# Another load order and another instruction order in the first third of a two-image attention and mixture-of-experts kernel

## What was changed

The first piece of the small operands (identity, layernorm columns, `wq`, `off_w1`) is loaded ahead of image 1's pixels instead of behind them. VectorE normalises image 0, and one half of its channel layout, before it takes image 1's statistics. The 11 zero products at the start of TensorE's list stand behind image 0's queries, and image 0's `offsets` behind those. ScalarE has image 0's offsets and positions before image 1's normalisation and both query copies, loses one explicit table load there (it comes back behind `logit(0, 0)`), and has `offset_gelu(1)` and `offset_tanh(0)` ahead of `bias_h1(0)`. GpSimd's list changes in `bias_last_weights`, `slot_embeds_norm(0)` and `biased(1)`. All lists, and the ring with them, are in another order up to the first expert products; no instruction's shape changes. The ring's order, and the late parts of the lists, are left out here:

```diff
...
@@ -316,8 +315,8 @@
             @block.sync
             def _(sp):
                 sp.dma_start(xs[:, 0:TILES], x[0].rearrange("t p d -> p t d")).then_inc(g.x_loaded, 16)
+                sp.dma_start(cols[:, 0:FOR_QUERIES], small[:, 0:FOR_QUERIES]).then_inc(g.early, 16)
                 sp.dma_start(xs[:, TILES:TT], x[1].rearrange("t p d -> p t d")).then_inc(g.x1_loaded, 16)
-                sp.dma_start(cols[:, 0:FOR_QUERIES], small[:, 0:FOR_QUERIES]).then_inc(g.early, 16)
                 sp.dma_start(cols[:, BIAS_AT:FOR_BIAS], small[:, BIAS_AT:FOR_BIAS]).then_inc(g.for_bias, 16)
                 for column, name in ((b2_col, "cpb_b2"), (w3_col, "cpb_w3")):
                     lo, hi = COLS[name]
@@ -437,14 +436,15 @@
                 norm_rstd(0)
                 norm_rstd(1)
                 bias_weights()
+                bias_last_weights()
                 offset_products()
                 spread_positions(0)
-                bias_last_weights()
                 spread_positions(1)
                 spread_positions(2)
                 spread_positions(3)
+                slot_embeds_norm(0)
                 biased(0)
-                slot_embeds_norm(0)
+                biased(1)
                 slot_embeds_scale(0)
                 slot_embeds_norm(1)
                 slot_embeds_scale(1)
@@ -452,7 +452,6 @@
                 pool.wait_ge(g.p_xn_ready, TILES)
                 w1_low(0)
                 w1_low(1)
-                biased(1)
                 hidden_low(0, 0)
                 hidden_low(0, 1)
                 hidden_low(0, 2)
...
@@ -835,58 +834,58 @@
                 statistics(0)
                 variance(0)
+                normed(0)
+                normed_half(0, 1)
                 statistics(1)
                 variance(1)
-                normed(0)
-                normed(1)
-                normed_half(0, 1)
                 offset_products()
                 offset_sums(0)
+                normed(1)
+                key_positions(0)
                 bias_weights()
                 offsets(0)
-                key_positions(0)
+                positions(0)
                 offset_sums(1)
-                positions(0)
-                offsets(1)
                 bias_h1(0)
                 grid(0)
+                offsets(1)
+                key_positions(1)
                 bias_h2(0)
-                key_positions(1)
                 hats(0)
                 overlaps(0)
-                weights(0)
                 bias_h2(1)
                 positions(1)
-                own_samples(0)
+                weights(0)
                 bias_h2(2)
                 grid(1)
+                own_samples(0)
...
@@ -1183,56 +1182,56 @@
                     copy(se_p[0][:, d, half * BANK:(half + 1) * BANK], ring_bank("seT", 0, n)[:],
                          scale=col("gamma_slot")[:, d:d + 1]).then_inc(g.se_hi_done, 1)
-                load_table(ACT.Gelu, 0)
-                load_table(ACT.Gelu, 1)
                 normed(0, 0)
+                offset_gelu(0)
+                offset_tanh_by_group(0)
+                position_log(0)
                 normed(1, 0, 1)
                 queries(0)
                 queries(1)
-                offset_gelu(0)
-                offset_tanh_by_group(0)
-                position_log(0)
+                load_table(ACT.Gelu, 1)
+                slot_embeds_square(0, 1)
                 offset_gelu(1)
-                tokens(0)
+                offset_tanh(0)
                 bias_h1(0)
                 offset_tanh_by_group(1)
-                offset_tanh(0)
-                slot_embeds_square(0, 1)
                 distances(0)
                 bias_h1(1)
+                slot_embeds_square(2, 3)
+                bias_h1(2)
                 position_log(1)
-                bias_h1(2)
+                bias_h1(3)
+                tokens(0)
                 offset_tanh(1)
-                bias_h1(3)
-                slot_embeds_square(2, 3)
+                slot_embeds_square(4, 5)
+                bias_h1(4)
+                tokens(1)
+                distances(1)
                 keys_values(0)
                 bias_rows_out(0)
-                bias_h1(4)
-                distances(1)
-                slot_embeds_square(4, 5)
+                slot_embeds_square(6, 7)
                 bias_h1(5)
-                tokens(1)
                 bias_rows_out(1)
-                slot_embeds_square(6, 7)
...
```

More of the change, by code:

```diff
@@ L132 @@
 RING_USES = (
[L133 to L146, removed]
+    _of(1, "chan", 0) + _of(1, "q", 0) + _of(0, "offsets", 0) + _of(1, "grp", 0) + _of(0, "tokens", 0) + _of(1, "offsets", 0)
@@ new lines @@
+    + _of(1, "tokens", 0) + _of(0, "last", 0) + _of(0, "samples", 0) + _of(0, "kv", 0) + _of(0, "sim", 0) + _of(0, "last", 1)
+    + _of(0, "lastT", 0, 1) + _of(0, "seT", 0) + _of(0, "pv", 0) + _of(0, "proj", 0) + _of(1, "samples", 0) + _of(1, "kv", 0)
+    + _of(0, "last", 2) + _of(0, "seT", 1, 2) + _of(0, "xnT", 0) + _of(0, "last", 3) + _of(0, "seT", 3) + _of(1, "sim", 0)
+    + _of(0, "logit", 0, 1, 2) + _of(0, "logitT", 0, 1) + _of(0, "lastT", 2) + _of(0, "logit", 3) + _of(0, "lastT", 3)
+    + _of(0, "disp", 0) + _of(0, "logitT", 2, 3) + _of(0, "disp", 1) + _of(0, "comb", 0) + _of(0, "up", 0, 1, 2, 3)
@@ new lines @@
+    + _of(1, "pv", 0) + _of(0, "disp", 2) + _of(0, "up", 4) + _of(0, "disp", 3) + _of(1, "proj", 0) + _of(0, "up", 5, 6)
+    + _of(0, "comb", 1, 2) + _of(0, "up", 7, 8) + _of(1, "xnT", 0) + _of(0, "up", 9) + _of(0, "comb", 3) + _of(0, "up", 10)
+    + _of(1, "logit", 0) + _of(0, "up", 11) + _of(1, "logit", 1) + _of(0, "up", 12, 13) + _of(1, "logit", 2, 3)
+    + _of(1, "logitT", 0, 1, 2) + _of(1, "z", 0, 1) + _of(1, "logitT", 3) + _of(0, "up", 14, 15) + _of(1, "z", 2, 3)
+    + _of(1, "disp", 0, 1, 2, 3) + _of(1, "up", 0, 1, 2, 3) + _of(1, "comb", 0) + _of(0, "out", 0) + _of(1, "up", 4, 5)
@@ L147 @@
+    + _of(0, "out", 1) + _of(1, "comb", 1) + _of(1, "up", 6, 7) + _of(1, "comb", 2) + _of(1, "up", 8, 9, 10)
+    + _of(1, "comb", 3) + _of(1, "up", 11, 12, 13, 14, 15) + _of(1, "out", 0, 1))
 RING_BANKS = 4
@@ L837, in _ @@
                 variance(0)
+                normed(0)
+                normed_half(0, 1)
                 statistics(1)
                 variance(1)
-                normed(0)
-                normed(1)
-                normed_half(0, 1)
                 offset_products()
                 offset_sums(0)
+                normed(1)
+                key_positions(0)
                 bias_weights()
                 offsets(0)
-                key_positions(0)
+                positions(0)
                 offset_sums(1)
-                positions(0)
-                offsets(1)
                 bias_h1(0)
                 grid(0)
+                offsets(1)
+                key_positions(1)
                 bias_h2(0)
-                key_positions(1)
                 hats(0)
                 overlaps(0)
-                weights(0)
                 bias_h2(1)
                 positions(1)
-                own_samples(0)
+                weights(0)
                 bias_h2(2)
                 grid(1)
+                own_samples(0)
                 bias_h2(3)
+                bias_h2(4)
+                hats(1)
                 scores(0)
-                hats(1)
                 overlaps(1)
                 bias_sum(0)
-                weights(1)
-                bias_h2(4)
-                own_samples(1)
                 bias_sum(1)
@@ L875, in _ @@
                 slot_embeds_low(0)
+                weights(1)
                 bias_h2(6)
                 residual(0)
+                own_samples(1)
                 prep_norm(0)
-                scores(1)
                 prep_scale(0)
-                bias_sum(2)
                 bias_h2(7)
                 slot_embeds_low(1)
+                slot_embeds_low(2)
                 prep_normT(0)
-                slot_embeds_low(2)
+                scores(1)
                 slot_embeds_low(3)
@@ L889, in _ @@
                 col_maxima(0, 0)
+                bias_sum(2)
                 col_maxima(0, 1)
@@ L1191, in _ @@
                 queries(1)
-                offset_gelu(0)
-                offset_tanh_by_group(0)
-                position_log(0)
+                load_table(ACT.Gelu, 1)
+                slot_embeds_square(0, 1)
                 offset_gelu(1)
-                tokens(0)
+                offset_tanh(0)
                 bias_h1(0)
                 offset_tanh_by_group(1)
-                offset_tanh(0)
-                slot_embeds_square(0, 1)
                 distances(0)
                 bias_h1(1)
+                slot_embeds_square(2, 3)
+                bias_h1(2)
                 position_log(1)
-                bias_h1(2)
+                bias_h1(3)
+                tokens(0)
                 offset_tanh(1)
-                bias_h1(3)
-                slot_embeds_square(2, 3)
+                slot_embeds_square(4, 5)
+                bias_h1(4)
```

(71 more changed lines are left out.)

## The computation

```python
# attention, per window (8 groups = heads, 4 keys)
q       = wq @ layernorm(layernorm(x))
offsets = tanh(off_w2 @ gelu(conv6x6_stride4(q) + off_b1)) * 4
kv      = bilinear_sample(xn, grid + offsets)            # k = wk @ kv, v = wv @ kv
pos     = query_grid - key_grid(offsets)
bias    = relu(relu(sign(pos)*log1p(|pos|) @ cpb_w1 + b1) @ cpb_w2 + b2) @ cpb_w3
x       = x + out_w @ (softmax(q.k/4 + bias) @ v) + out_b
# experts (8 experts x 128 slots)
xn, se  = rmsnorm(layernorm(x)) * gamma_x, rmsnorm(slot_embeds) * gamma_slot
logits  = xn @ se.T
slots   = softmax(logits, tokens).T @ xn
out     = x + softmax(logits, slots) @ (gelu(slots @ w1) @ w2)
```

## The kernel as it stood

| | before |
|---|---|
| median of 3 runs | 193.49 us (192.09 to 194.15) |
| profiled execution: its time, its span | 192.1 us, 190.3 us |
| spans of the 8 cores | 188.4 to 190.3 us |
| TensorE (PE) busy | 182.1 us, 96% of the span |
| VectorE (DVE) / ScalarE (ACT) / GpSimd (POOL) busy | 98.7 / 95.4 / 74.2 us |
| PE share of the chain that ended last | 84% |
| `L1347` (`keep_clock`), 24 of its 32 products | 8.6 us |

### Profiler output for the unedited kernel

How to read it: one execution, slowest core, us unless ns; L and a number is a source line. 1 busy time by engine, 2 the same in 40 slices (tenths; PEclk the granted TensorE clock), 3 DMA queues, 4 the chain that set the end, 5 groups by cost and what they waited for, 6 DMA issues and landing times.

```text
span 190.3 us, 3079 instructions; the slowest of 8 cores (188.4 to 190.3 us)
## 1 busy us (share of the span) xinstructions
PE 182.1 (96%) x1150; PEld 148.5 (78%) x1150; DVE 98.7 (52%) x212; ACT 95.4 (50%) x188; POOL 74.2 (39%) x75
## 2 busy tenths in 40 slices
PE   6688999998999999999999999999999999999994
PEld 5446345455688789898988988898989998998994
DVE  2659886649678872592644394426411502421361
ACT  3149898779638964474042659736311332212330
POOL 2354139972920034554572004222500852462500
PEclk9969999999999999999999999999999999999999
DMA  6698100000042000000000000000010000000001
GB/s 128 173 284 268 56 5 2 0 3 0 0 148 76 0 0 0 5 0 0 0 5 0 2 0 0 3 0 0 0 31 0 28 3 0 0 0 3 0 0 55
DMA packets 4350, 6.08 MB, mean 32 GB/s; under 512 B 496, under 2 KB 3696, under 8 KB 4336
## 3 DMA queue, kind: packets, MB, share of 16 engines
q1 hardware_dynamic: 4336, 5.89, 10.7%
HBM read 5.37 MB, written 0.52 MB: 31 GB/s over the span
## 4 chain that ended last, share of the span: by engine, by line
PE 84%; DMA 3%; POOL 3%; issue 3%; ACT 3%; DVE 1%; SPq 0%; DVEq 0%; POOLq 0%
PE bank L1336 38%; PE banks L1336 27%; DMA small_operands<-small 3%; PE banks L1481 3%; POOL logits L413 2%; PE bank L1587 2%; PE bank L1578 2%; PE bank L1568 2%; PE bank L1495 2%; PE banks L1464 2%; ACT h L1058 1%; PE bank L1385 1%; ACT L1044 1%; PE banks L1374 1%; PE bank L1533 1%
## 5 line engine op out<-in xcount | busy, mean ns | idle before, releaser
L367 POOL TENSOR_TENSOR hidden_lo<-h_f,hidden_hi 128x512 fp32r<-128x512 f32 x32 | 44.0, 1377 | 79.6 <-DVE hidden_hi L810 79.6
L1153 ACT ACTIVATE h_f<-bank,col_rec 128x512 f32<-128x512 f32 x32 | 21.7, 688 | 33.4 <-PE bank L1336 25.2
L1336 PE MATMUL banks<-comb_hi,hidden_hi 128*128 128x256 f32 x128 | 36.7, 286 | 0.0
L1336 PE MATMUL banks<-comb_lo,hidden_hi 128*128 128x256 f32 x128 | 36.2, 283 | 0.0
L1336 PE MATMUL banks<-comb_hi,hidden_lo 128*128 128x256 f32 x128 | 36.1, 282 | 0.0
L810 DVE CAST hidden_hi<-h_f 128x512 fp32r<-128x512 f32 x32 | 18.3, 574 | 33.0 <-ACT h_f L1153 19.4
L1336 PE MATMUL bank<-z_hi,disp_hi 128*128 128x512 f32 x64 | 26.2, 409 | 0.0
L1336 PE MATMUL bank<-z_lo,disp_hi 128*128 128x512 f32 x64 | 25.2, 394 | 0.0
L1336 PE MATMUL bank<-z_hi,disp_lo 128*128 128x512 f32 x64 | 25.1, 393 | 0.0
L1336 PEld LDWEIGHTS banks<-comb_hi,hidden_lo 128*128 128x128 f32 x128 | 24.5, 191 | 0.3
L1336 PEld LDWEIGHTS banks<-comb_hi,hidden_hi 128*128 128x128 f32 x128 | 24.5, 191 | 0.3
(11 more groups left out here) (191 smaller groups left out, 357.7 us busy)
## 6 DMA issues: line engine op xcount, KB each, us to landing
w_in<-w SPq DMA_DIRECT2D x2, 1024.0 KB, 10.4
logits<-slot_embeds SPq DMA_DIRECT2D x1, 1024.0 KB, 14.5
small_operands<-small SPq DMA_DIRECT2D x1, 539.5 KB, 7.3
small_operands<-small SPq DMA_DIRECT2D x1, 521.5 KB, 8.9
xs<-x SPq DMA_DIRECT2D x2, 256.0 KB, 3.1
out<-xs SPq DMA_DIRECT2D x4, 128.0 KB, 1.7
small_operands<-small SPq DMA_DIRECT2D x1, 385.0 KB, 14.9
small_operands<-small SPq DMA_DIRECT2D x1, 212.5 KB, 6.5
```

Of the source, the lines that this page charges most:

```text
L367: pool.tensor_tensor(lo, h_f[:, i % 2], hi.bitcast(F32), ALU.subtract).then_inc(g.h_lo_ready, 1)
L1153: act.activation(h_f[:, i % 2], ring_bank("up", p, i)[:], ACT.Gelu, scale=col_rec[:, p, i // 2:i // 2 + 1])\
L1336: last = pe.matmul(ps, stationary[u], moving[v], start=first and i == 0 and j == 0, stop=final and i == len(steps) - 1 and j == len(TERMS) ...
```

## Forecast, written ahead of the run

Bound up to the first bias step by a chain of short steps through all engines, then by nearly full TensorE. 193.5 + 1.5 (longer chain to the first bias activation) - 1 (image 0's earlier steps) = 194.0 us, range 191.6 to 196.2 us.

## Timing with the edit

New time over old: 1.0097, so slower.

| | before | after |
|---|---|---|
| median of 20 runs | 192.56 us | 194.11 us |
| ratio | | 1.0097, 95% interval 1.0073 to 1.0122 |
| profiled execution: spans of the 8 cores | 188.4 to 190.3 us | 191.1 to 192.4 us |
| TensorE busy, share of the span | 182.1 us, 96% | 181.8 us, 94% |

At 192.56 us it stands for 1.9 us.

What follows compares the result with a forecast made beforehand.

Steps and rivals of the forecast that it cites:

- the first operand piece, waited for until 8.20 us: Ahead of image 0's transposes: loaded before image 1's pixels, this piece should land 1 to 1.7 us earlier.
- the eleven products run mostly at 0.45 us: Between image 0's queries and offsets on TensorE: zero products, the last ones faster, take 3.5 to 4.9 us from about 9.3 us.
- the offsets then start at 13 to 14 us: Image 0's offsets on TensorE start about where they did before; the position logarithm still ends near 15.75 us.
- ScalarE's chain through image 1: Normalisation, queries and GpSimd's products delay the first bias activation from 18.12 to 20.4 us; 1.5 us of loss remain.
- image 0's earlier steps: Later in the lists, image 0's steps come earlier; with TensorE full this returns at most about 1 us.
- the base of 193.5 us: Whole kernel before the change: the starting time to which the forecast added its loss and return.
- The way to a gain that was named: Upper clock during the eleven zero products: they take 2.5 us, the load's gain survives, 191 us; faster by over 1%: chance 0.18.

## Afterwards

### Why the forecast of a small loss held, and where its steps missed

The main cause of the 1.0% loss: eleven zero products that only keep TensorE's clock up were moved from a wait for data to a place between image 0's queries and its offsets. There they took 5.0 us on the slowest core, all at the slow clock, so the offsets started at 13.7 us (median core) instead of 11.6, and all later work moved with them. Moving them back is not enough by itself: with the eleven at the head again TensorE waited for `off_act`, the clock fell on all eight cores at 8.5 to 11.9 us, and the kernel was still 0.8% slower. Without them at all it was 1.1% slower. With the eleven at the head and eight more in TensorE's next wait, the changed kernel was level with the old one (ratio 1.0015, 0.9971 to 1.0059) in the executions in which the clock stayed up. In the old kernel the move of the eleven alone cost 2.0%.

The balance at the first bias step, medians: load order with VectorE's new order -0.7 us (offsets at 10.9 us with the clock held, 11.6 before); the eleven products +2.8 us (13.7 against 10.9); from offsets to bias step 5.0 us instead of 4.0, +1.0 us; together +3.1 us. The last term is argued from the timeline, not tried alone: image 1's queries and five zero products now stand ahead of image 0's first bias step on TensorE, and its positions were ready 1.2 us before it started.

The slowest core sets the kernel's time, and it lost less, 2.1 us in the profiled executions (190.3 to 192.4). Before, it was already 1.8 us behind the median core at the first bias step: its clock had fallen, and its first operands had come late. From that core to the slowest core after, the offsets moved by 0.7 us (13.54 to 14.27), the stretch from there to the first bias step grew by 1.2 us (3.9 to 5.1), and the rest by 0.15 us.

- Forecast: the first operand piece, waited for until 8.20 us, lands 1 to 1.7 us earlier. It was there by 4.4 us on the slowest core, where ScalarE's first table load waits for it, so nearly 4 us earlier. Only 1.0 us of that showed: image 0's transposes start at 6.5 instead of 7.5 us (medians), now bound by the normalisation. The load order alone, in the old kernel, cost 1.8%, as VectorE then waits for image 1's pixels first.
- Forecast: the eleven products run mostly at 0.45 us and take 3.5 to 4.9 us. This held: from the first of them to the offsets it was 3.9 to 4.9 us on the eight cores.
- Forecast: the offsets then start at 13 to 14 us, "about where they did". The first half held, 13.1 to 14.3 us on the eight cores. The second half is the step that failed: 13.54 us was the start on the one core of the kernel before whose clock had fallen to half at 9.5 us; on the others it was 10.7 to 12.1 us. A loss of 2.1 us on the median core was booked as none.
- Forecast: ScalarE's chain through image 1 puts the first bias activation from 18.12 to 20.4 us, of which 1.5 us remain as a loss. The activation ran at 21.3 us on the slowest core and at 20.6 us on the median one, so the chain is real, but it is not what costs here. With that activation moved ahead of image 1's offset Gelu, and so 0.5 us closer to the bias step, the kernel was no faster (ratio 1.0127, 1.0104 to 1.0151). TensorE had queued work to do meanwhile (sampling offsets, four zero products, image 1's offsets, tokens). Between the first bias step and the first expert product lay 47.4 us before and 47.5 us after.
- Forecast: image 0's earlier steps return up to 1 us. They returned nothing; the same 47.4 and 47.5 us say so.
- The sum, +0.5 us, came from a loss put in the wrong place and a return that did not exist; measured were +1.9 us. The direction and the range held, the size was short by a factor of nearly four. That 194.0 us was forecast and 194.11 measured is luck: the base of 193.5 us was the median of three runs, and over twenty it is 192.56 us, so a base 0.9 us too high covered most of a loss 1.4 us too small.
- The way to a gain that was named, the upper clock during all eleven products and 191 us, occurred on no core: the first rise was at 12.0 us or later, and they began at 9.1 to 9.4 us. With the eleven back at the head and the clock held by eight more, the kernel is level, not at 191 us. Image 1's queries and five zero products stand ahead of image 0's first bias step, whose positions were ready 1.2 us before it started. And on the slowest core ScalarE waited 1.39 us for the load of the slot embeddings ahead of its first bias activation: from the bias step to the end this core took 174.4 us, where cores without the wait took 173.0 to 173.3 us.

What stays open: whether the first bias step ahead of image 1's queries, and the first bias activation ahead of the squares of the slot embeddings, with the clock held, would turn this order into a gain. Neither was tried.

### What to carry to other kernels

Products that keep the clock up belong where TensorE waits anyway; in front of a dependent step they are work on the critical path, at the slow rate. Left out, they lost the same time again here through the clock (1.1% slower instead of 1.0%). Before an order is costed, find the mark after which nearly everything is constant (here the first bias step, with 173 us behind it on the median core in every version, and up to 174.4 us on a core that waited for the slot embeddings) and compare that mark on all cores, not on the slowest alone: the slowest may be slow for a reason of its own. Before a load is brought forward, look for an engine whose list waits first for the load that it passes: here that made the old kernel 1.8% slower.

### What the runs showed of the hardware

- The clock column shows 1.00 ahead of the trace's first clock event, whatever the clock was: in the kernel before, zero products at the head ran 0.43 us apart in stretches shown as 1.00 (4.91 us for 11), and 0.23 us apart later. One core has no clock event at all, and its products went from 0.43 to 0.23 us apart all the same. The spacing of equal products is the better witness. The level at the start is the lower one, 1.2 GHz, and the first rise came 2.9 to 5.5 us after the first product in the old kernel (products from 1.5 us, rise at 4.4 to 7.0 us). The Trainium skill, "TensorE: Matmul & The Clock Gate", Part 1, says that the default state is throttled and activity releases it, and that the point of release varies from run to run; the trace agrees, across cores of one run.
- Waits of about 2 us went with falls of the clock, but not one for one. In the kernel before, the one core that fell had waited 1.83 us for the first operand piece; two others waited 1.6 us and kept the clock. In the changed kernel with the eleven zero products back at the head, TensorE stood idle for 1.9 to 3.0 us ahead of the offsets, and all eight cores fell to 1.2 GHz, between 8.5 and 11.9 us, one of them before this wait. With that wait filled by eight zero products none fell in the profiled execution.
- One fall cost 1.3 us when it met the chain ahead of a full TensorE: in the kernel before, the core that fell started its first bias step at 17.4 us, and a core whose transposes had begun just as late (8.19 against 8.24 us) but which kept its clock started it at 16.1 us.
- A table load of ScalarE took 1.28 us, and the next activation started 0.01 to 0.02 us behind it (load at 14.95 us, logarithm at 16.24 us). The Trainium skill, "ScalarE: Activation LUTs", What ACT_TABLE_LOAD costs, gives the same 1283 ns and a drain of about 1380 ns on top. No such drain shows here, and the measurement decides.
